# Five parts of a node tile's transformation in one burst

### Which function is being tuned?

```python
def _rgcn_layer(x, W, self_w, b, src, dst, edge_type, num_nodes):
    xW = jnp.einsum('ni,rio->rno', x, W)          # 8 relations, 256 to 256
    msg = xW[edge_type, src]                      # 40000 edges
    agg = jax.ops.segment_sum(msg, dst, num_segments=num_nodes)   # 2500 nodes
    return agg + x @ self_w + b
h = jax.nn.relu(_rgcn_layer(x, W1, self_w1, b1, ...))
out = _rgcn_layer(h, W2, self_w2, b2, ...)
```

### What was edited?

In ScalarE's and TensorE's loops, the five parts of a tile (evictions there, matmuls here) are done together in the step g = 5b + 7 and none in the four steps after it. VectorE's eviction of part 0 moves from step 5b + 8 to step 5b + 7. The last tile's turn comes in step 101 and its parts in step 102. Banks, semaphores, one-hots and gathers are as before.

```diff
                 for g in range(steps + lag):
                     if g + HOTROWS - 1 < GROUPS:
                         onehots(g + HOTROWS - 1)
-                    if g >= lag:
-                        put(g - lag)
+                    if g >= lag and (g - lag) % STEPS == 0:
+                        for n in range(g - lag, min(g - lag + STEPS, steps)):
+                            put(n)
@@
-                    b = (g - (lag + 1)) // STEPS
-                    if 0 <= b < TILES and g == STEPS * b + lag + 1:
+                    b = (g - lag) // STEPS
+                    if 0 <= b < TILES and g == STEPS * b + lag:
                         put_self(b)
@@
-                    if g >= lag:
-                        multiply(g - lag)
+                    if g >= lag and (g - lag) % STEPS == 0:
+                        for n in range(g - lag, min(g - lag + STEPS, steps)):
+                            multiply(n)
```

### Where does the old version spend its time?

How to read it: one execution, slowest core, us unless ns; L and a number is a source line. 1 busy time by engine, 2 the same in 40 slices (tenths; PEclk the granted TensorE clock), 3 DMA queues, 4 the chain that set the end, 5 groups by cost and what they waited for, 6 DMA issues and landing times. The chain is left out here.

```text
span 2345.7 us, 37369 instructions
## 1 busy us (share of the span) xinstructions
PE 1903.5 (81%) x10428; PEld 1600.1 (68%) x10428; DVE 1192.7 (51%) x2634; ACT 993.0 (42%) x2190; POOL 943.2 (40%) x877
## 2 busy tenths in 40 slices
PE   5995878868767777775479999949989875899996
PEld 3873666656645555554469999847878764799996
DVE  6331222122177877753755555554434566566663
ACT  1545565555355555462413333334434431233332
POOL 0116777777177777773013333330000000333332
PEclk9997989898889999997569999969999975899998
DMA  4895676676447645451413633243323457324252
GB/s 161 348 372 175 208 261 232 221 258 220 179 148 254 211 144 179 127 167 58 137 39 104 205 71 92 33 141 122 113 92 120 139 207 285 117 40 122 44 173 53
DMA packets 114297, 373.79 MB, mean 159 GB/s; under 512 B 18868, under 2 KB 60320, under 8 KB 96672
## 3 DMA queue, kind: packets, MB, share of 16 engines
q1 hardware_dynamic: 49856, 154.81, 18.0%
q0 software_dynamic: 48096, 106.74, 17.7%
q10 hardware_dynamic: 16128, 109.58, 12.2%
HBM read 240.00 MB, written 131.07 MB: 158 GB/s over the span
## 5 line engine op out<-in xcount | busy, mean ns | idle before, releaser
L2044 PE MATMUL ps<-ring,halves 128*128 x3384 | 579.0, 326 | 12.4 <-SPq L2006 4.8
L2044 PEld LDWEIGHTS ps<-ring,halves 128*128 128x128 f32 x3384 | 486.4, 192 | 54.6 <-issue 14.1
L1385 POOL DMA_INDIRECT ring<-tab_rel_next,gidx_relation x313 | 346.3, 1107 | 139.7 <-issue 95.1
L1111 POOL DMA_INDIRECT relation_rest<-tab_rel,gidx_relation x313 | 317.7, 1015 | 105.5 <-issue 93.9
L2153 ACT ACTIVATE x_all<-ps 128x512 f32<-128x512 f32 x188 | 113.1, 602 | 453.9 <-PE ps L2063 453.9
L1186 PE MATMUL ps<-relation_rest,slots 128*128 x784 | 218.3, 427 | 104.8 <-SPq L1026 104.3
L1457 PE MATMUL ps<-ring,slots 128*128 x784 | 211.9, 420 | 107.9 <-SPq L1296 79.3
L1186 PEld LDWEIGHTS ps<-relation_rest,slots 128*128 128x128 f32 x784 | 162.0, 212 | 146.7 <-issue 120.0
L1457 PEld LDWEIGHTS ps<-ring,slots 128*128 128x128 f32 x784 | 155.3, 207 | 152.6 <-issue 130.4
L1692 PE MATMUL ps<-node_rows,blocks 128*128 128x512 f32 (+1 forms) x1200 | 256.5, 364 | 0.1
L1692 PEld LDWEIGHTS ps<-node_rows,blocks 128*128 128x128 f32 x1200 | 201.6, 193 | 30.5 <-ACT blocks L1582 0.6
(11 more groups left out here) (265 smaller groups left out, 2775.1 us busy)
## 6 DMA issues: line engine op xcount, KB each, us to landing
ring<-split_weights SPq DMA_DIRECT2D x12, 4096.0 KB, 14.6
split_weights<-relation_rest ACTq DMA_DIRECT2D x40, 1024.0 KB, 6.9
slots<-tab_counts SPq DMA_DIRECT2D x40, 640.0 KB, 3.9
relation_rest<-in_ffn_units ACTq DMA_DIRECT2D x20, 1024.0 KB, 6.0
tab_rel<-relation_rest SPq DMA_DIRECT2D x20, 1024.0 KB, 5.9
tab_rel_next<-relation_rest ACTq DMA_DIRECT2D x20, 1024.0 KB, 4.7
tab_counts<-ring ACTq DMA_DIRECT2D x20, 640.0 KB, 3.9
strip<-tab_counts SPq DMA_DIRECT2D x20, 640.0 KB, 3.9
```

The source lines that it names most:

```text
L1111: nc.gpsimd.indirect_dma_start(rows[:, s * wide:s * wide + D], None, table, bass.IndirectOffsetOnAxis(ap=gidx[:, t:t + 1], axis=0)).then_i ...
L1385: nc.gpsimd.indirect_dma_start(rows[:, s * wide:s * wide + width], None, table, bass.IndirectOffsetOnAxis(ap=gidx[:, t:t + 1], axis=0)).th ...
L2044: ins = nc.tensor.matmul(to, lhs[left], weights(slot, right, at, n), start=first and (left, right) == (0, 0), stop=last and left == 1)
```

### How fast was the old version?

| | |
|---|---|
| time, median of 3 runs | 2349.68 us (2344.98 to 2353.63) |
| profiled execution | 2347.51 us, span 2345.7 us, granted clock 0.896 |
| TensorE busy over the span | 1903.5 us (81%) |
| VectorE, ScalarE, GpSimd busy | 1192.7, 993.0, 943.2 us |
| aggregations of the stage (L1186) | 218.3 us busy, first at 194.4, last at 621.4 us |
| parts of the stage (L1209) | 164.8 us busy, first at 235.0, last at 634.0 us |
| first gather of the next stage | after 44.6 us without one |

### What did the forecast say?

GpSimd's gathers set the pace; TensorE's work after its last wait for rows sets the stage's end. That work takes 34.0 us instead of 36.3, so 2349.7 becomes 2347.4 us, range 2336 to 2358.

### What happened to the run time?

The kernel needs nearly the same time, 0.15% more.

The kernel became slightly slower. Its median is 2353.19 us (42 runs, 2347.16 to 2361.80) against 2350.24 us of the kernel before, timed beside it (42 runs, 2340.75 to 2357.68). The ratio is 1.0015 with a 95% interval of 1.0008 to 1.0022: 3.5 us on 2350, between 1.9 and 5.2. The profiled execution took 2355.95 us, with a span of 2354.1 us and a granted clock of 0.896, the same clock as before.

What follows compares the result with a forecast made beforehand.

Steps and rivals of the forecast that it cites:

- the body of the stage doesn't count: From about 194 to 635 us gathers set the pace; 17 us saved at joints nearly all only lengthens waits for rows.
- The forecast of the slow side: Aggregations come later, the ring of 32 rows fills, gathers stop some 0.7 us in each of 20 tiles: 2363; slower 0.11.
- two parts would be ahead at the last wait for rows: At TensorE's last wait for rows, 598.41 us, burst order would already have done parts 83 and 84.
- what TensorE has left: After 598.41 us: 8 aggregations and 17 parts, 36.3 us before; burst order 32.3 plus some 1.7 showing, 34.0 us.
- the turn of tile 18: In TensorE's work after 598.41 us, one of two turns put at 0.15 us each.
- the joints: Parts between aggregations take 1.57 us, parts in a row 1.36: 0.21 us saved at each of four joints a tile.
- the last turn: At the stage's end, no part behind it hides VectorE's two halves, so some 1.7 us show.

### Why was the prediction wrong?

The prediction was 2347.4 us, a gain of 2.3 us; the change lost 3.5 us (ratio 1.0015, 1.0008 to 1.0022). The measured time lies in the range of 2336 to 2358 us and within the half per cent that had the chance of 0.72, but the direction was wrong.

In what follows, a burst is the five parts of a node tile in a row, and the tail is the stretch from the start of aggregation 92 to the start of the stage's last eviction, in which 6 aggregations and 15 parts are left in either order. "At full clock" means less the 1.6 us that a spell of TensorE's half clock cost in some profiles.

**The main cause.** The loss sits in the last three of the 20 node tiles. With bursts in those three alone and the old order elsewhere, the ratio was 1.0013 (1.0001 to 1.0024); with bursts in the other 17 alone it was 0.9997 (0.9987 to 1.0008). From aggregation 92 on TensorE no longer waits for rows and sets the end of the stage. There the single parts behind the aggregations had been filler: while TensorE worked on them, VectorE finished what the next turn or part needs, and TensorE's queue read the number of the next group's first tile. The burst does that work first, and the waits lie bare. At full clock the tail takes 33.6 us in place of 29.7, 3.9 us more, which is the measured loss within its interval.

**Right: the body of the stage doesn't count.** The gathers set the pace there, with 0.6 us of waiting for free rows, and the shorter joints of the bursts only changed which waits TensorE had: 13.4 us less for rows, 16.3 us more for VectorE. Aggregation 92 began 410.6 us after the stage's first one before, and 410.1 us after. The forecast of the slow side, a full ring that stops the gathers, didn't come; the loss came another way.

**Wrong, and enough to turn the sign: two parts would be ahead at the last wait for rows.** The prediction summed what TensorE has left, 34.0 us in burst order for 36.3 before. The sum began at the last wait of the kernel before, at group 90 (598.41 us), where the burst order has done two parts more. But an order that does its aggregations in a row arrives at rows sooner, and its last wait was a new one, of 2.81 us, at group 92 (605.34 us). At that point both orders have done exactly 85 parts. The lead of two parts, about 3 us of the forecast, had been spent on waiting. Begun at aggregation 92, the prediction's own terms give 30.9 us (34.0 less two aggregations of 1.55) for the 29.7 of the kernel before: a loss of 1.2 us and not a gain of 2.3. Of the 6.2 us between the forecast and the tails at full clock, 3.5 are this step; the other 2.7 are mis-sized terms, nearly all of it the turn of tile 18.

**Wrong: the joints.** Parts behind each other do start 1.36 us apart and not 1.57, which saves 0.84 us for the four parts of the burst at group 92. But aggregations behind each other take 1.74 us each (VectorE's additions start 1.74 us apart), where one with parts around it takes 1.55. The four in the tail lose 0.76 us, and one alone behind a wait takes 1.65 (0.1 more at each of two). The sum had only the saving, and kept 1.55 us.

**Wrong, and the most mis-sized term: the turn of tile 18.** The sum gave it 0.15 us. It costs 2.8 us: the four aggregations before it begin at 614.99 and take 1.74 us each, and the next one starts only at 624.77. Some 1.5 us of it is a chain over two other engines. ScalarE evicts the burst and only then makes the high half of an expert's weight for a later stage; VectorE stands 8.32 us waiting to make the low half, and holds back the additions of three groups behind it; the turn needs their sum. With the high half made ahead of the evictions TensorE no longer idled before the turn, and the stretch took 8.29 us in place of 9.78.

The other 1.3 us I read from the trace as TensorE's own queue; no run moved that read. The read of the next group's first tile stands behind the turn, and in the kernel after it starts only when the turn does:

```profile
L1179 PEldq TENSOR_LOAD <-first_tile_of_group x3: 299/887/889, 615.4 to 623.0; - x3
```

These are the reads from 615 to 626 us of the kernel after (minimum, median and maximum of one in ns, then first and last start). The last begins at 623.0 and takes some 0.9 us, and the aggregation follows at 624.77. In the kernel before the read for the same group started at 616.7 us and the aggregation at 620.14, with a whole aggregation, the turn and a part between. The profile puts the 1.35 us before this aggregation down to VectorE's addition, but the addition that it needs (group 93) had started at 620.62 and taken 0.41 us. With the high half made first the 1.3 us stayed: VectorE's sum for the turn was ready at 623.15, 0.57 us before the row of aggregations ended, and only then, at 623.2, did the read begin, and took 0.94 us. In the kernel before that sum was ready at 616.58, ahead of aggregation 96. So, as I read it, these 1.3 us too come from having no part between the last additions and the turn.

**Right in kind: the last turn.** Its missing cover was forecast at 1.7 us. From turn to burst it was 1.35 us (632.80 to 634.15). Placed ahead of the last part of the burst before it, with the high half made first as well, it cost 0.14 us, and the tail fell to 31.0 us at full clock.

The sum for the tail, over the kernel before: 2 x 0.1 for the two single aggregations, 0.76 for the four in a row, 2.6 for tile 18's turn (2.8 less its former 0.23), 1.2 for the last turn, less 0.84 for the joints, is 3.9 us; measured 33.6 - 29.7 = 3.9.

**What stays open.** In four of the five profiles with bursts in the body, TensorE had half the clock for some microseconds at the tail's start, which cost 1.6 us each time. The kernel with bursts in the 17 first tiles had it too and was not measurably slower over 12 runs, so I don't count it to the change; but its interval (up to 1.9 us) leaves room for it. Counted in full it would make the loss 5.5 us, a little above the measured 1.9 to 5.2. How often the kernel before has it there stays open, with one profile of it. Why aggregations in a row take 0.19 us more each stays open too. Timing alone can't tell the 1.5 us of the weight chain either: with that chain removed the ratio was 1.0015 (1.0002 to 1.0029).

### What carries over to other kernels?

Small pieces of work between larger ones are filler: they cover the latency of other engines and of the engine's own scalar reads. Before grouping them, ask at the end of the stage, where the last supplier has finished, what will stand between a producer's result and its use. An engine that takes a burst in program order also delays everything it does behind the burst, so follow its next item through the other in-order engines. And a sum over a tail must begin at the last wait of the new order, which need not be that of the old one.

### What did the runs show of the hardware?

- A read of a number into TensorE's registers takes 0.3 to 0.9 us and caused no wait where matmuls were queued ahead of it (0.9 us at 616.7 in the kernel before, hidden behind an aggregation, the turn and a part). Where the queue had stood at a turn until VectorE's sum was ready, the read and the register work after it left 1.3 to 1.8 us between the starts of the turn and of the next aggregation (0.92 to 1.36 us of it idle); a turn with a part behind it takes 0.14.
- Four-matmul aggregations in a row start 1.74 us apart, but one followed by a part of another kind gives way after 1.55 us. I had expected the row to be the faster form; the cause stays open.
- In four profiles, after waits of 2.81 to 3.29 us for rows, TensorE ran its next aggregation and what followed in part at half clock (2.44 us for an aggregation that takes 1.65); in a fifth, after one of 2.47 us, it didn't. The fall came some 0.5 to 1.2 us after the work had begun again. In stretches of 0.5 us the granted clock is 0.50 or 1.00, but for those in which it changes: 1.2 and 2.4 GHz. The price was 1.6 us each time. The Trainium skill, "TensorE: Matmul & The Clock Gate", section "HAM oscillation — how this bites in real kernels", describes that waits for DMA between short pieces of matmul work send the engine back to the half clock. The traces here agree in kind, each fall followed such a wait, though the work before it was not short (a burst and four aggregations, some 13 us).
